# One-hot tables of a graph network: ScalarE scales three of eight weight columns, ahead of its reads

## The chip, the cores and the metric

The kernel runs on one core of one Trainium2 chip. The metric is the device time of one execution in microseconds; the lower, the better. An engine here means one of TensorE (PE in the rows; its weight loads are PEld), VectorE (DVE), ScalarE (ACT), GpSimd (POOL) and SyncE (SP); each works through its own instructions in their order and meets the others through semaphores.

## The reference, cut to what matters

A residual stack over 3125 nodes with 256 features: four pairs of a graph layer and a feed-forward layer, each on the layer norm of what came before. The change touches none of the layers' arithmetic, only how two tables are built which the third and the fourth graph layer use. The edges are fixed (`src`, `dst`, 103125 of them, sorted by `dst`) and so are their weights:

```
x = x + _L2_gnn_ref(_layernorm(x), edge_index, L2_gnn_W, L2_gnn_b, L2_gnn_a, 3125)
...
x = x + _L3_gnn_ref(_layernorm(x), edge_weight, L3_gnn_W, L3_gnn_b, src, dst)
...
def _L3_gnn_ref(h, sym_norm, W, b, src, dst):
    hw = jnp.matmul(h, W)
    msg = hw[src] * sym_norm[:, None]
    agg = jax.ops.segment_sum(msg, dst, num_segments=n_nodes)
    return jax.nn.relu(agg + b)
```

The kernel turns these gathers and sums over edges into dense products. One table holds for each pair of nodes how many edges join them (the counts, for the third graph layer), the other the sum of the weights of these edges (for the fourth).

## The kernel before, in words

`build_program` calls one phase after another; each allocates its buffers and semaphores, runs its own block on every engine and ends at a barrier. The change lies in `table_phase`, the phase that fills the two tables, about 500 us in the middle of the execution.

The nodes are cut into 25 tiles of 128, and one empty tile is added, so that there are 13 **pairs** of tiles. Each node has 64 slots for its edges, so a pair has 2 x 64 slots, laid on the 128 partitions. For each slot three numbers are kept: the low seven bits of the neighbour's index (`low_c`), its high bits, which are its tile (`high_c`, shifted by 25 for the second tile of the pair), and the edge's weight (`w_c`).

A pair is worked in 16 **portions** (`CHUNKS`) of eight nodes each (`CHUNK`). For a portion VectorE makes, in `build`, a one-hot matrix of the low bits (`hot`, line 2488: 8 x 128 columns), a one-hot matrix of the high bits (the first half of `spread`, line 2486: 8 x 50 columns) and the same times the weight (the second half of `spread`, line 2490: 8 x 50). Line 2489 is a drain between the compares and the multiplication, which reads what they wrote. `hot` and `spread` have four buffers (`AHEAD`): line 2485 makes VectorE wait until TensorE has summed the portion four before.

TensorE, in `sum_pairs`, multiplies for each of the eight nodes `hot` by `spread` (line 2516): 128 x 100 numbers, counts and weights side by side, in one of two PSUM buffers (`p_pair`). It waits for VectorE's portion (`hot_ready`) and for ScalarE to have read the portion two before (`pairs_read`). ScalarE, in `read`, copies the counts into a bf16 slab (line 2538) and the weights into an fp32 slab (line 2539).

After the 16 portions of a pair TensorE turns the count slab, 50 blocks of 128 x 128 in seven groups (line 2522), into one of two PSUM buffers (`p_turn`), and ScalarE copies each group out as part of `count_row` (line 2545); TensorE may begin a third group when the first is copied. Only then does TensorE go on: it turns the slots of the pair after the next (line 2504) and sums the first portion of the next pair. VectorE meanwhile opens the next pair (lines 2472 to 2480: three short copies out of PSUM and a drain) and goes on building portions as far as the four buffers allow. SyncE stores the weight slab after a pair's reads and the count rows after the turns (lines 2429 and 2432), while GpSimd gathers rows for a later layer in the first pairs.

The pairs run in a loop of six rounds with two pairs each, and a thirteenth pair behind it (`all_pairs`). Every engine goes through it by itself; the order on each is that of the code:

```
for c in range(CHUNKS):
    act.wait_ge(pairs_summed, i * CHUNKS + (c + (AHEAD + 1)))
    ...
act.wait_ge(row_stored, i * 16 + 16)
for t in range(TURNS):
    act.wait_ge(row_turned, i * TURNS + (t + 1))
```

Of the kernel before, what the change touches and what calls it, by code (L numbers as in the profile page):

```python
# [15 lines left out]
ALU = mybir.AluOpType  # L16
ACT = mybir.ActivationFunctionType
AX = mybir.AxisListType

P = 128  # L20
# [2344 lines left out]
def table_phase(nc, name, a, slots, count_rows, weight_slabs, xt_dram, left, right_rows):  # L2365
# [5 lines left out]
    HALF = CHUNK // 2  # L2371
    AHEAD = 4
    TURNS = -(-BOTH // CHUNK)
    with ExitStack() as ctx:
# [7 lines left out]
        high_c = s.sb("high_c", [P, P])  # L2382
        w_c = s.sb("w_c", [P, P])
        hot = [s.sb(f"hot{b}", [P, CHUNK, P]) for b in range(AHEAD)]
# [15 lines left out]
        slots_turned = s.sem("slots_turned")  # L2400
        slots_read = s.sem("slots_read")
        hot_ready = s.sem("hot_ready")
        pairs_summed = s.sem("pairs_summed")
        pairs_read = s.sem("pairs_read")
# [13 lines left out]
        with nc.Block() as block:  # L2418
# [38 lines left out]
            def _(dve):  # L2457
# [7 lines left out]
                def across_tiles(v, n, m):  # L2465
                    return v.rearrange("p (n a) -> p n a", a=1).to_broadcast([P, n, m])
# [7 lines left out]
                def build(i, v):  # L2474
                    dve.wait_ge(slots_turned, i + 1)
                    pick(i + 1)
                    dve.tensor_copy(low_c[:], p_slot[:, 0:P])
                    dve.tensor_scalar(high_c[:], p_slot[:, P:2 * P], second[:, 0:1], None, ALU.add)
                    dve.tensor_copy(w_c[:], p_slot[:, 2 * P:3 * P])
                    dve.drain().then_inc(slots_read, 1)  # L2480
                    for c in range(CHUNKS):
                        at = slice(c * CHUNK, (c + 1) * CHUNK)
                        to = spread[c % AHEAD]

                        dve.wait_ge(pairs_summed, i * CHUNKS + (c + 1))
                        dve.tensor_tensor(to[:, :, 0:BOTH], across_tiles(high_c[:, at], CHUNK, BOTH), counting(CHUNK, BOTH),
                                          ALU.is_equal)
                        dve.tensor_tensor(hot[c % AHEAD][:], across_tiles(low_c[:, at], CHUNK, P), counting(CHUNK, P), ALU.is_equal)  # L2488
                        dve.drain()
                        dve.tensor_tensor(to[:, :, BOTH:2 * BOTH], to[:, :, 0:BOTH], across_tiles(w_c[:, at], CHUNK, BOTH),  # L2490
                                          ALU.mult).then_inc(hot_ready, 1)
                    dve.drain()
# [5 lines left out]
            def _(pe):  # L2498
# [9 lines left out]
                def sum_pairs(i, v):  # L2508
                    pe.wait_ge(slots_read, i + 1)
                    turn_slots(i + 1)  # L2510
                    for c in range(CHUNKS):
                        pe.wait_ge(hot_ready, i * CHUNKS + (c + 1))
                        pe.wait_ge(pairs_read, i * CHUNKS + (c + 1))
                        for r in range(CHUNK):
# [14 lines left out]
            @block.scalar  # L2529
            def _(act):  # L2530
                def read(i, v):

                    act.wait_ge(slab_stored, i * 16 + 16)
                    for c in range(CHUNKS):
                        act.wait_ge(pairs_summed, i * CHUNKS + (c + (AHEAD + 1)))
                        at = slice(c * CHUNK, (c + 1) * CHUNK)
                        of = p_pair[c % 2][:, :, 0:HALF * 2 * BOTH].rearrange("p b (r n) -> p n b r", r=HALF)
                        act.activation(count_slab[:, :, at].rearrange("p n (b r) -> p n b r", b=2), of[:, 0:BOTH], ACT.Copy)
                        act.activation(weight_slab[v][:, :, at].rearrange("p n (b r) -> p n b r", b=2),
                                       of[:, BOTH:2 * BOTH], ACT.Copy).then_inc(pairs_read, 1)  # L2540
                    act.wait_ge(row_stored, i * 16 + 16)
                    for t in range(TURNS):
# [4 lines left out]

                act.sem_inc(pairs_read, 2)
                all_pairs(act, read)

# [414 lines left out]
```

## Time and profile before

| what | value |
|---|---|
| median of 3 runs | 4476.58 us (4467.7 to 4478.12) |
| the profiled execution's own time | 4475.12 us |
| its span | 4473.6 us |
| busy: TensorE, VectorE, GpSimd, ScalarE | 3039.9 (68%), 2546.9 (57%), 1428.2 (32%), 1119.1 us (25%) |
| mean granted TensorE clock | 0.83 of full speed |
| the tables' first portion starts, last count rows start | 2097.37 us, 2601.59 us |

The shares are means over a dozen phases with different limits. Within the tables the picture is another one than over the span, so the rows further down are of that stretch. A row of the order of time says when an instruction (or a run of equal ones) started, how long it took, on which engine and line, what it wrote and read, and in brackets how long its engine had stood idle and which engine's work ended the wait; `issue` there stands for a wait that the profile can't name.

### The profile page before, as it was taken

To read this page: it belongs to the slowest core of one execution; us is meant where nothing else is said; L and a number is where in the kernel's file an instruction comes from. 1 tells how busy PE (TensorE), PEld (TensorE's weight loads), DVE (VectorE), ACT (ScalarE), POOL (GpSimd) and SP (SyncE) were. 2 spreads that over 40 slices of the span, in tenths; PEclk is the share of its full clock that TensorE was granted. 3 is DMA by queue.
4 is the path that set the end of the run, shared out by engine and by line. 5 is a ranking of instruction groups with operands and counts; after the bars stand their busy time and mean duration, and the time that the engine had idled before them with its cause. 6 is when DMAs were issued, how large, how long until landed. Compare 5 with 4: busy or idle time off the path is not lost. (4 is left out here: it accounts for less than half of the span.)

```text
span 4473.6 us, 49630 instructions
## 1 busy us (share of the span) xinstructions
PE 3039.9 (68%) x14277; PEld 2259.8 (51%) x14277; DVE 2546.9 (57%) x4638; ACT 1119.1 (25%) x2246; POOL 1428.2 (32%) x1393
## 2 busy tenths in 40 slices
PE   4334554555545454866888859999948995599598
PEld 2111211111111133645888847777738884588487
DVE  7468777777777744435999961111135665233343
ACT  1111111111111111221555533333315551000122
POOL 4666666666666525443500000000000000001243
PEclk8667677777777676987999969999978997799799
DMA  2466666666666562442544350000055443555333
GB/s 92 150 191 200 195 196 195 195 199 194 195 194 198 165 207 87 68 85 59 224 176 170 159 189 21 12 12 12 6 102 166 143 132 108 194 191 175 106 64 54
DMA packets 289833, 613.00 MB, mean 137 GB/s; under 512 B 52204, under 2 KB 195696, under 8 KB 279760
## 3 DMA queue, kind: packets, MB, share of 16 engines
q0 software_dynamic: 105584, 294.01, 24.5%
q1 hardware_dynamic: 166800, 267.12, 17.5%
q10 hardware_dynamic: 17360, 50.80, 3.8%
q8 instruction: 43, 0.70, 0.1%
q14 instruction: 46, 0.38, 0.0%
HBM read 437.46 MB, written 176.95 MB: 137 GB/s over the span
## 5 line engine op out<-in xcount | busy, mean ns | idle before, releaser
L2047 PE MATMUL gnn_p_msg<-gnn_msg,gnn_ident 128*128 128x512 f32 x928 | 660.5, 878 | 761.8 <-issue 426.9
L2000 POOL DMA_INDIRECT gnn_got<-kv,gnn_index x928 | 881.1, 949 | 445.6 <-issue 308.5
L2047 PEld LDWEIGHTS gnn_p_msg<-gnn_msg,gnn_ident 128*128 128x128 f32 x928 | 254.7, 288 | 1167.2 <-issue 1167.2
L2516 PE MATMUL tables_p_pair<-tables_spread,tables_hot 128*128 128x100 f32 x3328 | 396.2, 278 | 18.1 <-DVE tables_spread L2490 16.1
L2516 PEld LDWEIGHTS tables_p_pair<-tables_spread,tables_hot 128*128 128x128 f32 x3328 | 381.8, 193 | 32.0 <-DVE tables_spread L2490 28.6
L2121 DVE TENSOR_TENSOR gnn_prod<-gnn_got,gnn_p_both 128x2048 f32<-128x2048 f32 x116 | 265.4, 2288 | 213.0 <-issue 145.8
L737 DVE SCALAR_TENSOR_TENSOR ffn_acc<-ffn_pC,ffn_gates,ffn_acc 128x256 f32<-128x256 f32 x200 | 88.9, 481 | 395.2 <-PE ffn_pC L588 395.2
L2797 PE MATMUL gnn_p_sum<-gnn_hs,gnn_edge 128*128 x2500 | 288.3, 278 | 35.3 <-DVE gnn_edge L2827 35.0
L2797 PEld LDWEIGHTS gnn_p_sum<-gnn_hs,gnn_edge 128*128 128x128 f32 x2500 | 285.5, 194 | 39.4 <-issue 39.2
L2135 DVE TENSOR_TENSOR gnn_msg<-gnn_got,gnn_p_both 128x2048 f32<-128x2048 f32 x116 | 264.7, 2281 | 69.4 <-issue 36.5
L1141 PE MATMUL ffn_pA<-ffn_hw,ffn_slabs 128*128 128x256 f32 x1250 | 275.0, 382 | 33.1 <-DMA ffn_beta<-in_L_ffn_beta 33.1
L508 ACT ACTIVATE ffn_h<-ffn_pA,ffn_hb,ffn_hs 128x384 f32<-128x384 f32 (+1 forms) x320 | 197.4, 617 | 352.5 <-PE ffn_pA L558 352.5
L2124 DVE TENSOR_REDUCE gnn_score<-gnn_prod 128x64 f32<-128x2112 f32 x116 | 272.9, 2353 | 8.5
L1141 PEld LDWEIGHTS ffn_pA<-ffn_hw,ffn_slabs 128*128 128x128 f32 x1250 | 238.1, 191 | 65.7 <-DMA ffn_beta<-in_L_ffn_beta 33.5
L2827 DVE SCALAR_TENSOR_TENSOR gnn_edge<-gnn_steep,gnn_cell 128x1152 f32<-128x1152 f32 (+1 forms) x150 | 190.5, 1270 | 130.2 <-PE gnn_p_sum L2797 81.0
L2488 DVE TENSOR_TENSOR tables_hot<-tables_low_c,tables_iota 128x1024 f32<-128x1024 f32 x208 | 253.5, 1219 | 0.0
L1030 POOL DMA_INDIRECT by_expert<-ffn_xn,ffn_place_i x100 | 97.7, 977 | 373.0 <-DVEq L1312 339.9
L2773 ACT ACTIVATE gnn_steep<-gnn_number,gnn_minus 128x1152 f32<-128x1152 f32 (+1 forms) x150 | 177.4, 1185 | 149.4 <-DVEq L2829 113.8
L148 POOL MEMSET h_epsb<- 128x1 f32 x1 | 0.1, 98 | 633.7 <-POOLq L51 633.7
L588 PE MATMUL ffn_pC<-ffn_wc,ffn_h 128*128 128x256 f32 x800 | 190.1, 395 | 3.9 <-DVE ffn_acc L726 3.9
L558 PE MATMUL ffn_pA<-ffn_all_xT,ffn_wa 128*128 x640 | 181.8, 438 | 0.0
L558 PE MATMUL ffn_pA<-ffn_h,ffn_wb 128*128 128x384 f32 (+1 forms) x640 | 178.8, 432 | 0.0
(417 smaller groups left out, 4606.6 us busy)
## 6 DMA issues: line engine op xcount, KB each, us to landing
weight_table<-tables_weight_slab SPq DMA_DIRECT2D x13, 3200.0 KB
count_table<-tables_count_row SPq DMA_DIRECT2D x13, 3200.0 KB
ffn_slabs<-weight_table SPq DMA_DIRECT2D x25, 1600.0 KB
gnn_cell<-count_table ACTq DMA_DIRECT2D x50, 576.0 KB, 3.8
state<-gnn_out SPq DMA_DIRECT2D x116, 136.0 KB
ffn_xs<-by_expert SPq DMA_DIRECT2D x60, 260.0 KB, 3.4
gnn_got<-kv,gnn_index POOLq DMA_INDIRECT x928
ffn_x<-x SPq DMA_DIRECT2D x20, 640.0 KB, 5.5
```

The source lines that it names most:

```text
L508: act.activation(to[:, m, t0 * P:t1 * P], pA[:, j % 4, 0:(t1 - t0) * P], hidden_act[layer][0], bias=hb[layer][:, e, m:m + 1], scale=scale) ...
L558: last = nc.tensor.matmul(pA[:, j % 4, 0:(t1 - t0) * P], w[:, e, k, m * P:(m + 1) * P], h1[:, k, t0 * P:t1 * P] if layer else all_xT[:, k, ...
L1141: last = nc.tensor.matmul(pA[j % 2][:, 0:F], slabs[:, j % SLABS, b * P:(b + 1) * P], hw[:, b, :], start=(b == 0), stop=(b == TILES - 1))
L2000: pool.indirect_dma_start(out=got[k][:, r, :], out_offset=None, in_=kv_dram, in_offset=rows_at(index[k][:, r:r + 1])).then_inc(gathered[k] ...
L2047: last = nc.tensor.matmul(p_msg[k][:], ident[:], msg[k][:, r:r + 2].rearrange("p r h d -> p (r h d)"), start=(r == 0), stop=(r == R - 2))
L2121: dve.tensor_tensor(prod[v][:, :, :, 0:HD], keys, over(p_q[v], wide, "p (a h d) -> p a h d", a=1, h=HEADS), ALU.mult)
L2124: dve.tensor_reduce(score[v][:, 0:R, :].rearrange("p r h -> p (r h)"), prod[v][:].rearrange("p r h d -> p (r h) d"), AX.X, ALU.add)
L2135: dve.tensor_tensor(msg[k][:], values, over(p_weight[v], wide, "p (r h a) -> p r h a", h=HEADS, a=1), ALU.mult).then_inc(released[k], 1)
L2488: dve.tensor_tensor(hot[c % AHEAD][:], across_tiles(low_c[:, at], CHUNK, P), counting(CHUNK, P), ALU.is_equal)
L2516: last = nc.tensor.matmul(at, hot[c % AHEAD][:, r, :], spread[c % AHEAD][:, r, :], start=True, stop=True)
L2797: last = nc.tensor.matmul(p_sum[:, to:to + C], of[:, b * P:(b + 1) * P], rhs.rearrange("p a d -> p (a d)"), start=False, stop=False)
L2827: dve.scalar_tensor_tensor(edge[v][:, 0:w], steep[v][:, 0:w], 1.0, cell[k][:, 0:w], ALU.min, ALU.mult).then_inc(edge_ready, 1)
```

## The change

ScalarE takes over three of the eight weight columns of each portion (`SCALED`): for each it writes the 50 one-hot columns times the weight, with the weight as a scale operand of one number per partition. VectorE multiplies the other five. A new semaphore, signalled by VectorE's drain, tells ScalarE that the one-hots are there (`ones_ready`), and another tells TensorE that ScalarE's columns are (`scaled`). ScalarE scales portion c + 2 ahead of reading portion c; the first two portions of the next pair it scales behind the pair's last read and ahead of the count rows. The weights' column has two buffers, one for each pair in turn, since ScalarE may still read the one while VectorE fills the other.

```diff
@@ table_phase
+    SCALED = 3
...
-        w_c = s.sb("w_c", [P, P])
+        w_c = [s.sb(f"w_c{v}", [P, P]) for v in range(2)]
...
+        ones_ready = s.sem("ones_ready")
         hot_ready = s.sem("hot_ready")
+        scaled = s.sem("scaled")
...
-                    dve.tensor_copy(w_c[:], p_slot[:, 2 * P:3 * P])
+                    dve.tensor_copy(w_c[v][:], p_slot[:, 2 * P:3 * P])
...
-                        dve.drain()
-                        dve.tensor_tensor(to[:, :, BOTH:2 * BOTH], to[:, :, 0:BOTH], across_tiles(w_c[:, at], CHUNK, BOTH),
-                                          ALU.mult).then_inc(hot_ready, 1)
+                        dve.drain().then_inc(ones_ready, 1)
+                        own = slice(c * CHUNK + SCALED, (c + 1) * CHUNK)
+                        dve.tensor_tensor(to[:, SCALED:, BOTH:2 * BOTH], to[:, SCALED:, 0:BOTH],
+                                          across_tiles(w_c[v][:, own], CHUNK - SCALED, BOTH), ALU.mult).then_inc(hot_ready, 1)
...
                         pe.wait_ge(hot_ready, i * CHUNKS + (c + 1))
+                        pe.wait_ge(scaled, i * CHUNKS + (c + 1))
...
+                def scale(i, v, c):
+
+                    act.wait_ge(ones_ready, i * CHUNKS + (c + 1))
+                    for r in range(SCALED):
+                        of = spread[c % AHEAD][:, r]
+                        last = act.activation(of[:, BOTH:2 * BOTH], of[:, 0:BOTH], ACT.Copy,
+                                              scale=w_c[v][:, c * CHUNK + r:c * CHUNK + r + 1])
+                    last.then_inc(scaled, 1)
+
                 def read(i, v):
 
                     act.wait_ge(slab_stored, i * 16 + 16)
                     for c in range(CHUNKS):
+                        if c + 2 < CHUNKS:
+                            scale(i, v, c + 2)
                         act.wait_ge(pairs_summed, i * CHUNKS + (c + (AHEAD + 1)))
...
+                    if not (isinstance(i, int) and i == PAIRS - 1):
+                        scale(i + 1, 1 - v, 0)
+                        scale(i + 1, 1 - v, 1)
                     act.wait_ge(row_stored, i * 16 + 16)
...
                 act.sem_inc(pairs_read, 2)
+                scale(0, 0, 0)
+                scale(0, 0, 1)
                 all_pairs(act, read)
```

How the instructions stand now is to be seen at two places. The first is the change of pair on ScalarE, before the change: the reads of the pair's last two portions (lines 2538 and 2539), and then at once the count rows (line 2545).

```order
L2538 ACTIVATE tables_count_slab<-tables_p_pair0 128x50x8
L2539 ACTIVATE tables_weight_slab0<-tables_p_pair0 128x50x8
L2535 REGISTER_ALU
L2538 ACTIVATE tables_count_slab<-tables_p_pair1 128x50x8
L2539 ACTIVATE tables_weight_slab0<-tables_p_pair1 128x50x8
L2543 ISA
L2545 ACTIVATE tables_count_row<-tables_p_turn0 128x1024
L2543 REGISTER_ALU
L2545 ACTIVATE tables_count_row<-tables_p_turn1 128x1024
```

Here the first count row follows the last read with nothing but its own wait between.

The same place on ScalarE with the change: the reads are now lines 2554 and 2555, the scalings line 2541, the count rows line 2564; `w_c1` is the next pair's column of weights.

```order
L2554 ACTIVATE tables_count_slab<-tables_p_pair0 128x50x8
L2555 ACTIVATE tables_weight_slab0<-tables_p_pair0 128x50x8
L2551 REGISTER_ALU
L2554 ACTIVATE tables_count_slab<-tables_p_pair1 128x50x8
L2555 ACTIVATE tables_weight_slab0<-tables_p_pair1 128x50x8
L2538 ISA
L2541 ACTIVATE tables_spread0<-tables_spread0,tables_w_c1 128x50 x3
L2538 REGISTER_ALU
L2541 ACTIVATE tables_spread1<-tables_spread1,tables_w_c1 128x50 x3
L2562 ISA
L2564 ACTIVATE tables_count_row<-tables_p_turn0 128x1024
```

Six scalings, with two waits for VectorE's portions of the next pair, have moved in between the last read and the first count row.

The second place is VectorE at the opening of a pair and its first portion, with the change; the compares are now lines 2489 and 2491, the multiplication line 2494.

```order
L2475 COPY tables_picked<-slots 128x384
L2480 COPY tables_low_c<-tables_p_slot 128x128
L2481 TENSOR_SCALAR tables_high_c<-tables_p_slot,tables_second 128x128
L2482 COPY tables_w_c<-tables_p_slot 128x128
L2488 ISA
L2489 TENSOR_TENSOR tables_spread<-tables_high_c,tables_iota 128x8x50
L2491 TENSOR_TENSOR tables_hot<-tables_low_c,tables_iota 128x1024
L2494 TENSOR_TENSOR tables_spread<-tables_spread,tables_w_c 128x5x50
```

The order on VectorE is what it was; only the multiplication has shrunk from 8 x 50 to 5 x 50 columns.

## Rows read from the trace of the kernel before

**Rows 1.** Busy time, granted clock, DMA share and GB/s of single pairs, read to read.

```profile
core 0: us, PE busy (x) PEld busy (x) DVE busy (x) ACT busy (x) POOL busy (x), PEclk, DMA share, GB/s
2135.90:2174.24 38.34, 34.19 (x309) 32.17 (x309) 36.19 (x53) 20.25 (x39) 32.55 (x20) 1.00 0.64 239
...
2251.39:2290.19 38.80, 34.38 (x309) 32.20 (x309) 36.93 (x53) 20.26 (x40) 0.00 (x0) 1.00 0.40 169
...
2328.51:2367.68 39.17, 35.61 (x309) 33.20 (x309) 36.91 (x53) 20.59 (x39) 0.00 (x0) 0.96 0.40 167
...
2444.79:2483.70 38.91, 35.43 (x309) 33.27 (x309) 36.15 (x53) 20.51 (x39) 0.00 (x0) 0.96 0.40 168
...
2560.82:2599.92 39.10, 35.63 (x309) 33.30 (x309) 34.77 (x48) 20.53 (x39) 0.00 (x0) 0.96 0.40 168
```

**Rows 2.** Order of time on VectorE: end of pair 0, then pair 3 into pair 4.

```profile
2133.22 0.58 DVE L2490 TENSOR_TENSOR tables_spread<-tables_spread,tables_w_c 128x400 f32<-128x400 f32 x1
...
2135.50 0.64 DVE L2486 TENSOR_TENSOR tables_spread<-tables_high_c,tables_iota 128x400 f32<-128x400 f32 x1 [0.20 <-issue]
...
2221.93 0.58 DVE L2486 TENSOR_TENSOR tables_spread<-tables_high_c,tables_iota 128x400 f32<-128x400 f32 x1
...
2246.91 0.57 DVE L2486 TENSOR_TENSOR tables_spread<-tables_high_c,tables_iota 128x400 f32<-128x400 f32 x1
...
2248.69 0.58 DVE L2490 TENSOR_TENSOR tables_spread<-tables_spread,tables_w_c 128x400 f32<-128x400 f32 x1
...
2251.35 0.58 DVE L2486 TENSOR_TENSOR tables_spread<-tables_high_c,tables_iota 128x400 f32<-128x400 f32 x1 [0.20 <-PE tables_p_pair L2516]
2251.85 1.22 DVE L2488 TENSOR_TENSOR tables_hot<-tables_low_c,tables_iota 128x1024 f32<-128x1024 f32 x1
2253.14 0.57 DVE L2490 TENSOR_TENSOR tables_spread<-tables_spread,tables_w_c 128x400 f32<-128x400 f32 x1
...
2260.73 0.58 DVE L2486 TENSOR_TENSOR tables_spread<-tables_high_c,tables_iota 128x400 f32<-128x400 f32 x1 [0.20 <-PE tables_p_pair L2516]
```

**Rows 3.** Order of time on TensorE and ScalarE at two changes of pair.

```profile
2214.75 5.88 ACT L2545 ACTIVATE tables_count_row<-tables_p_turn 128x1024 f32<-128x1024 bf16 x7 [0.79 <-PE tables_p_turn L2522]
...
2219.96 20.04 PE L2516 MATMUL tables_p_pair<-tables_spread,tables_hot 128*128 128x100 f32 x176
...
2249.32 2.03 PE L2516 MATMUL tables_p_pair<-tables_spread,tables_hot 128*128 128x100 f32 x16 [0.24 <-DVE tables_spread L2490]
...
2251.79 0.50 ACT L2539 ACTIVATE tables_weight_slab<-tables_p_pair 128x400 f32<-128x400 f32 x1
...
2252.42 1.06 PE L2522 MATMUL tables_p_turn<-tables_ident,tables_count_slab 128*128 128x128 bf16 x16 [1.07 <-ACT tables_weight_slab L2539]
...
2253.07 5.88 ACT L2545 ACTIVATE tables_count_row<-tables_p_turn 128x1024 f32<-128x1024 bf16 x7 [0.79 <-PE tables_p_turn L2522]
...
2254.15 0.62 PE L2522 MATMUL tables_p_turn<-tables_ident,tables_count_slab 128*128 128x128 bf16 x8 [0.67 <-ACT tables_count_row L2545]
...
2258.76 3.49 PE L2516 MATMUL tables_p_pair<-tables_spread,tables_hot 128*128 128x100 f32 x30
```

**Rows 4.** Groups by line: VectorE's compare of 1024 and its multiplication of 400 elements.

```profile
L2488 DVE TENSOR_TENSOR tables_hot<-tables_low_c,tables_iota 128x1024 f32<-128x1024 f32 x208 | 253.5, 1219 | 0.0
...
L2490 DVE TENSOR_TENSOR tables_spread<-tables_spread,tables_w_c 128x400 f32<-128x400 f32 x208 | 119.8, 576 | 15.4
```

**Rows 5.** Order of time on VectorE in the front phase: a drain that signals stands between.

```profile
65.28 0.19 DVE L1815 SCALAR_TENSOR_TENSOR front_start<-front_rowf,front_within 128x25 f32<-128x25 f32 x1
65.58 0.19 DVE L1817 COPY front_record<-front_node 128x25 int32<-128x25 int32 x1
```

**Rows 6.** Groups by line and shape: ScalarE with none, one and two per-partition operands.

```profile
L1087 ACT ACTIVATE ffn_h<-ffn_pA,ffn_ha 128x256 f32<-128x256 f32 x174 | 82.4, 473 | 321.7 <-PE ffn_pA L1180 321.7
...
L508 ACT ACTIVATE ffn_h<-ffn_pA,ffn_hb,ffn_hs 128x256 f32<-128x256 f32 x160 | 90.1, 563 | 39.7 <-PE ffn_pA L558 39.7
...
L2760 ACT ACTIVATE gnn_fade<-gnn_h 128x50 f32<-128x50 f32 x1 | 0.2, 246 | 10.4 <-DMA gnn_h<-h 10.4
```

## The prediction

> **What bounds the kernel now.** I read the page's shares first (no engine is busy throughout, so an average over stages decides nothing), then the costliest groups, which name the stage, then a table of one stretch per pair, and last the order of time at two changes of pair. The change touches only the stage that builds the tables, 13 pairs long. In it VectorE is the fullest engine: in a pair of 38.34 us it is busy 36.19, TensorE 34.19, ScalarE 20.25 [rows 1]. So the pair looks bound by VectorE, with ScalarE half empty. The order of time says more. VectorE makes one portion (a chunk) every 2.27 us: eleven of them lie between the starts 2221.93 and 2246.91 [rows 2]. But at 2260.73, the fifth portion of the next pair, it waits 0.20 us for TensorE: four buffers are full and TensorE has summed none of the new pair yet [rows 2]. TensorE is late there because it turns the count slab first, and those turns are paced by ScalarE's count rows, which begin at 2253.07; TensorE's first portion begins 5.69 us later [rows 3]. Two chains thus end almost together: VectorE's portions, and last sum, reads, count rows, first sum of the next pair. A gain on the first is worth only what the second leaves.
>
> **The change part by part.**
>
> VectorE's multiplication goes from 400 to 250 elements. 400 take 576 ns, 1024 take 1219 [rows 4], 1.03 ns per element, so 150 fewer save 0.155 us a portion.
>
> The drain between compares and multiplication now sends a signal. The plain drain leaves 0.07 us (2251.85 + 1.22 to 2253.14 [rows 2]); a drain that signals, with nothing waited for behind it, leaves 0.11 (65.28 + 0.19 to 65.58 [rows 5]). Bounds 0 and 0.04; I take 0.03, since the one row of this very kind gives the upper end, in rounded numbers. The portion becomes 2.271 - 0.155 + 0.03 = 2.146 us. The Trainium skill, page "VectorE: DVE Perf Modes", section "The DRAIN you can't avoid", says that a semaphore after each operation costs nothing extra. By that rule the 0.03 falls away and the end sum below is about 5 us lower, 4489 us.
>
> ScalarE gets three scalings of 50 columns with the weight as a per-partition operand. 50 columns without such an operand take 246 ns, and a second operand of this kind adds 563 - 473 = 90 ns [rows 6]: 0.336 us each. The reads of a portion overlap by 0.10 (the second starts at 2251.79, ends 0.50 later, and the sum before them ended at 2251.35 [rows 3]: 0.94 for two of 0.50, with the hand-over). I take 0.236 us from start to start, 0.71 for three; without overlap it would be 1.0. ScalarE has room for it in mid-pair: 0.94 + 0.71 is below 2.146. The extra column buffer and TensorE's third wait cost nothing that a row shows: the copy of the weights is there before too, and TensorE waits for a value that comes within the time of the other two except as told now.
>
> What matters is where the scalings stand in ScalarE's order. Those of portions 0 and 1 of the next pair stand **ahead of the seven count rows**. They wait for VectorE's compares of portion 1 of that pair, and behind them wait the rows, TensorE's turns, its first sum, and from that VectorE's fifth portion: a ring. Round it, from TensorE's first portion of a pair to its first of the next:
> - first sum until VectorE's fifth portion starts, 2258.76 to 2260.73 [rows 2, 3]: 1.97
> - twelve portions of 2.146: 25.75
> - VectorE's opening of the pair: 2248.69 to 2251.35 is 2.66 where the loop turns back, 2133.22 to 2135.50 is 2.28 otherwise [rows 2]; less the 0.48 that separates two portions anyway (2.27 less the 1.79 from 2251.35 to 2253.14): 2.18 or 1.80
> - portion 0: 2.15
> - the compares of portion 1, 2251.35 to 2253.07 [rows 2], with the 0.03: 1.75
> - hand-over, 0.05 (2248.69 + 0.58 [rows 2] to 2249.32 [rows 3]), and three scalings: 0.76
> - from the first count row to TensorE's next first portion: 5.69, or 2214.75 to 2219.96, 5.21 [rows 3].
>
> The sum is 40.25 us where the loop turns back and 39.39 otherwise, 39.82 in the mean. Before, twelve pairs lie between 2135.90 and 2599.92 [rows 1]: 38.67 each. VectorE by itself would now need only 16 x 2.146 + 1.99 = 36.33, so it will stand some 3.5 us in each pair and the ring sets the pace. Twelve changes of pair x 1.15 = **+13.8 us**. The first pair is no full round, and the last has no scalings ahead of its rows; both differ by a few tenths, dropped.
>
> The granted clock: in three of the twelve pairs before the mean clock is 0.96, the first and last of them with 39.17 and 39.10 us against 38.80, and one with 38.91 against 38.34 [rows 1], so a fall costs 0.30 to 0.57, in the mean 0.41. Before the third turn TensorE stands 0.67 us (2254.15 [rows 3]). Now that stand is longer: its first two turns come 1.07 us after the last sum and take about a microsecond, and the third waits until ScalarE's first row is done. From the ring the last sum ends 1.97 + 23.61 + 1.75 + 0.76 + 0.94 + 0.05 + 2.03 = 31.1 us after the first began, the first row starts at 34.6, the third turn 1.08 behind that: a stand of 2.4 us instead of 0.67. I take it that the clock falls in all twelve; the bounds are none and all. The mean price of 0.41 x 12 gives **+5.0**. (The three falls before are inside the 38.67, so all twelve are counted here.)
>
> Everything else is untouched: the stores come in the same order and their transfers fill 0.40 of the DMA engines [rows 1]; the stages behind start when the tables end.
>
> Sum: +13.8 + 5.0 = +18.8 us on the profiled execution's own 4475.1, so **4494 us**, slower by 0.4%. That execution lies 1.5 us under the median of the runs shown, 4476.6.
>
> **The rivals.**
> - *VectorE's cut is the pair's cut: faster.* If the rows did not hold TensorE back, each pair would go to VectorE's 36.33: 12 x 2.3 = 28 us less, 4447. It decides itself at VectorE's fifth portion: TensorE must have its first sum done before VectorE has spent four portions, 8.6 us. For it speaks the busy table [rows 1]; against it the ring, where portion 0, compares of 1, scalings, rows and first sum take 2.15 + 1.75 + 0.76 + 5.45 + 1.97 = 12.1. It needs that chain 3.5 us shorter. Chance 0.08.
> - *ScalarE's wait ahead of the rows is short: no change.* If the rows start as soon after the last sum as now (1.72 us [rows 3]), the round is 31.1 + 1.72 + 5.45 = 38.3 us, 4471; with half of the wait left, about 4481. It needs compares that are done earlier than the ring says. Chance 0.20.
> - *The clock falls and stays down through the first sum.* At the lower of its two levels, 1.2 instead of 2.4 GHz, the 1.97 us at the head of the ring can double; twelve of these are 24 us, 4517 for all and 4506 for half. For it speaks the longer stand; against it that before, the clock was back ahead of the sums in the pairs where it fell. The Trainium skill, page "TensorE: Matmul & The Clock Gate", section "Why this matters for your kernels", advises to leave TensorE no idle gaps between bursts of matmuls, as the clock else falls back; this change lengthens just such a gap. Three falls in twelve shorter gaps agree with it in kind. Chance 0.12.
>
> **How the numbers follow.** My forecast has the remaining 0.60. Its lower bounds (free signal, -5.0, and no falls at all, -5.0) give 4484; scalings without overlap add 12 x 0.3 = 3.6. A measurement of this kernel can tell some 0.3%, 13 us, from no change, so about a quarter of the forecast (0.15) would show as no change, with the second rival 0.35; slower is 0.45 + 0.12 = 0.57, faster 0.08. The range goes from 4479, which takes in most of the second rival's half waits, to 4511, which takes in half of the third; the faster rival is left out.
>
> **What would show it.** Right: the multiplication near 0.42 us and 624 scalings near 0.33; VectorE waiting for TensorE at the fifth portion some 3.5 us in each pair; ScalarE's scalings of portion 1 released by VectorE's compares, the rows right behind; pairs of about 40 us. Wrong: pairs of 36 to 37 us with VectorE hardly waiting (the ring was opened somewhere), a count row that starts within 2 us of the last sum, or a multiplication still at 0.58. The clock's part is wrong if the mean clock of most pairs stays at 1.00.

## The result, and the profile after

The changed kernel takes 4533.3 us (median of 7 runs, 4519.8 to 4535.7), the kernel before 4474.8 on the same chip (8 runs): ratio 1.0126, 95% interval 1.0114 to 1.0137. The forecast was 4494, slower by 0.4%. The sign is right; the loss is three times the forecast one, above the range. The profiled execution took 4533.5 us, its span is 4532.0 against 4473.6 before.

First the parts of the change that can be priced by themselves, in the costliest groups of the tables stage of the changed kernel (line, operation, count, busy time, mean ns, idle time before them and what ended it):

```profile
L2491 DVE TENSOR_TENSOR tables_hot<-tables_low_c,tables_iota 128x1024 f32<-128x1024 f32 x208 | 253.4, 1218 | 0.0
L2541 ACT ACTIVATE tables_spread<-tables_spread,tables_w_c 128x50 f32<-128x50 f32 x624 | 164.0, 329 | 103.7 <-DVEq L2492 103.7
L2489 DVE TENSOR_TENSOR tables_spread<-tables_high_c,tables_iota 128x400 f32<-128x400 f32 x208 | 118.8, 571 | 82.9 <-PE tables_p_pair L2521 56.7 <-DMA ffn_wc<-in_L_ffn_expert_w 19.6 <-issue 6.5
...
L2494 DVE TENSOR_TENSOR tables_spread<-tables_spread,tables_w_c 128x250 f32<-128x250 f32 x208 | 87.3, 420 | 24.7
```

The multiplication fell from 576 [rows 4] to 420 ns, the scalings take 329 ns; 0.42 and 0.33 were forecast. New is the idle time: VectorE stands 82.9 us ahead of its first compare (L2489). "DMA ffn_wc" names a transfer of another stage: the releaser was not found there.

Second, one stretch per pair, here from the slots' turn at the head of one pair to the next (busy time of each engine, granted clock, DMA share, GB/s):

```profile
core 0: us, PE busy (x) PEld busy (x) DVE busy (x) ACT busy (x) POOL busy (x), PEclk, DMA share, GB/s
2097.30:2146.40 49.10, 40.36 (x313) 36.79 (x314) 43.48 (x68) 31.82 (x92) 38.61 (x23) 0.85 0.38 109
2146.40:2214.30 67.90, 45.36 (x311) 43.00 (x309) 34.82 (x52) 31.42 (x88) 27.89 (x28) 0.68 0.45 164
2214.30:2256.20 41.90, 37.22 (x310) 35.26 (x311) 34.03 (x52) 30.70 (x88) 0.00 (x0) 0.91 0.36 150
...
2339.00:2379.60 40.60, 35.55 (x311) 33.02 (x309) 34.02 (x52) 31.83 (x88) 0.00 (x0) 0.96 0.41 172
...
2461.80:2501.70 39.90, 35.03 (x310) 32.99 (x310) 34.03 (x52) 31.02 (x88) 0.00 (x0) 0.97 0.37 156
...
2584.80:2626.30 41.50, 37.17 (x312) 34.77 (x310) 34.03 (x52) 31.72 (x88) 0.00 (x0) 0.92 0.38 159
```

There are two losses, not one. The ten pairs from 2214.30 to 2626.30 take 41.2 us each, 2.5 more than the 38.67 before and 1.4 more than the forecast 39.8. And pair 1 (the second row) takes 67.9, where nothing unusual was forecast. Ten times 2.5, 29.2 for pair 1 and 1.5 for the stretch ahead of it (46.7 us from the head of pair 0 to that of pair 1, 45.1 before) make 56 of the span's 58.4 us; the other 2.4 lie ahead of the tables, whose first turn of slots starts at 2097.28 instead of 2094.93.

Third, an ordinary change of pair in order of time:

```profile
2248.50 0.57 DVE L2489 TENSOR_TENSOR tables_spread<-tables_high_c,tables_iota 128x400 f32<-128x400 f32 x1
2248.99 1.22 DVE L2491 TENSOR_TENSOR tables_hot<-tables_low_c,tables_iota 128x1024 f32<-128x1024 f32 x1
2250.32 0.42 DVE L2494 TENSOR_TENSOR tables_spread<-tables_spread,tables_w_c 128x250 f32<-128x250 f32 x1
...
2258.76 0.58 DVE L2489 TENSOR_TENSOR tables_spread<-tables_high_c,tables_iota 128x400 f32<-128x400 f32 x1 [3.70 <-PE tables_p_pair L2521]
...
2250.27 0.79 ACT L2541 ACTIVATE tables_spread<-tables_spread,tables_w_c 128x50 f32<-128x50 f32 x3 [0.79 <-DVEq L2492]
2250.96 3.74 ACT L2564 ACTIVATE tables_count_row<-tables_p_turn 128x1024 f32<-128x1024 bf16 x4
...
2245.87 2.00 PE L2521 MATMUL tables_p_pair<-tables_spread,tables_hot 128*128 128x100 f32 x16 [0.16 <-ACT tables_weight_slab L2555]
...
2252.02 0.62 PE L2527 MATMUL tables_p_turn<-tables_ident,tables_count_slab 128*128 128x128 bf16 x8 [2.02 <-ACT tables_count_row L2564]
...
2253.84 1.95 PE L2527 MATMUL tables_p_turn<-tables_ident,tables_count_slab 128*128 128x128 bf16 x16 [0.23 <-ACT tables_count_row L2564]
...
2298.10 6.06 PE L2521 MATMUL tables_p_pair<-tables_spread,tables_hot 128*128 128x100 f32 x40
...
2301.52 0.51 ACT L2554 ACTIVATE tables_count_slab<-tables_p_pair 128x400 bf16<-128x400 f32 x1 [2.87 <-PE tables_p_pair L2521]
```

The ring is there as forecast. The scalings of portion 1 (2250.27) wait for VectorE's compares, which end at 2250.21; the count rows follow at 2250.96, 3.09 us after the last sum (2247.87) instead of 1.72; TensorE stands 2.02 us before its third turn; VectorE stands 3.70 us at its fifth portion. New is what the clock does behind that stand: two turns of 1.95 us together (8 matmuls took 0.62 before [rows 3]), and at the next change a first sum of a pair that begins at 2298.10 and is read only at 2301.52: 3.42 us instead of 1.97.

Last, pair 1, ScalarE's reads, TensorE's sums and GpSimd's gathers:

```profile
2154.06 0.50 ACT L2554 ACTIVATE tables_count_slab<-tables_p_pair 128x400 bf16<-128x400 f32 x1 [3.26 <-PE tables_p_pair L2521]
...
2176.23 0.50 ACT L2554 ACTIVATE tables_count_slab<-tables_p_pair 128x400 bf16<-128x400 f32 x1 [11.89 <-DMA ffn_wc<-in_L_ffn_expert_w]
...
2185.45 0.50 ACT L2554 ACTIVATE tables_count_slab<-tables_p_pair 128x400 bf16<-128x400 f32 x1 [7.65 <-DMA ffn_wc<-in_L_ffn_expert_w]
...
2147.01 5.75 PE L2521 MATMUL tables_p_pair<-tables_spread,tables_hot 128*128 128x100 f32 x48
2155.10 7.35 PE L2521 MATMUL tables_p_pair<-tables_spread,tables_hot 128*128 128x100 f32 x32 [2.34 <-ACT tables_weight_slab L2555]
2163.82 3.71 PE L2521 MATMUL tables_p_pair<-tables_spread,tables_hot 128*128 128x100 f32 x16 [1.37 <-issue]
2177.28 3.71 PE L2521 MATMUL tables_p_pair<-tables_spread,tables_hot 128*128 128x100 f32 x16 [9.75 <-issue]
...
2143.35 1.85 POOL L2455 DMA_INDIRECT right<-xt,tables_right_at  x1 [0.30 <-issue]
...
2169.47 0.95 POOL L2455 DMA_INDIRECT left<-xt,tables_left_at  x1 [0.30 <-issue]
2170.72 0.95 POOL L2455 DMA_INDIRECT right<-xt,tables_right_at  x1 [0.30 <-issue]
...
2181.57 0.95 POOL L2455 DMA_INDIRECT right<-xt,tables_right_at  x1 [0.30 <-issue]
```

A portion is 16 matmul records here. The records of portions 3 and 4 end at 2162.45, and portion 4 is read at 2176.23, 13.8 us later; portion 5 ends at 2167.53 and is read at 2185.45, 17.9 later. ScalarE stood idle meanwhile (11.89 and 7.65 us), and VectorE started at the same instants. So the sums stand in the records as done, and the signal that they are done arrives late. (The profile models the ends of matmuls; but portion 5 starts at 2163.82 on the same engine, so portion 4 was issued 12 us ahead of its read.) The gathers, which need nothing of this, went out every 1.25 us instead of every 2.16, and the late signals end with them.

The load on the DMA engines does not go with it. Five microseconds of the stall, and then five of pair 1 before, where no signal is late (granted clock, DMA share and GB/s stand last):

```profile
2170.00:2175.00 5.00, 0.00 (x0) 0.00 (x0) 0.00 (x0) 0.00 (x0) 3.78 (x5) 0.50 0.39 103
```

```profile
2146.00:2151.00 5.00, 5.00 (x47) 5.00 (x47) 4.85 (x7) 2.65 (x6) 4.09 (x4) 1.00 1.02 418
```

### The profile page after: what moved, and what is told of

Same layout as the page of the kernel before. It is cut to its first block and busy times, and to the rows that moved or that the text cites. A ratio compares the mean times of both kernels' runs of the same rounds, so it can differ in the third digit from the quotient of the medians.

```text
span 4532.0 us, 50302 instructions
## 1 busy us (share of the span) xinstructions
PE 3089.4 (68%) x14277; PEld 2297.8 (51%) x14277; DVE 2515.2 (55%) x4638; ACT 1260.1 (28%) x2870; POOL 1407.4 (31%) x1393
## 5 line engine op out<-in xcount | busy, mean ns | idle before, releaser
L2047 PE MATMUL gnn_p_msg<-gnn_msg,gnn_ident 128*128 128x512 f32 x928 | 670.7, 890 | 749.3 <-issue 420.3
L2521 PE MATMUL tables_p_pair<-tables_spread,tables_hot 128*128 128x100 f32 x3328 | 412.5, 284 | 33.3 <-ACT tables_weight_slab L2555 20.1
L2521 PEld LDWEIGHTS tables_p_pair<-tables_spread,tables_hot 128*128 128x128 f32 x3328 | 399.4, 200 | 46.8 <-issue 44.6
L2818 PEld LDWEIGHTS gnn_p_sum<-gnn_hs,gnn_edge 128*128 128x128 f32 x2500 | 287.1, 195 | 37.9 <-issue 37.4
L2135 DVE TENSOR_TENSOR gnn_msg<-gnn_got,gnn_p_both 128x2048 f32<-128x2048 f32 x116 | 264.7, 2282 | 68.2 <-ACT gnn_p_both L2028 40.3
L2541 ACT ACTIVATE tables_spread<-tables_spread,tables_w_c 128x50 f32<-128x50 f32 x624 | 164.0, 329 | 103.7 <-DVEq L2492 103.7
```

The lines of the kernel that those rows point to most:

```text
L2047: last = nc.tensor.matmul(p_msg[k][:], ident[:], msg[k][:, r:r + 2].rearrange("p r h d -> p (r h d)"), start=(r == 0), stop=(r == R - 2))
L2135: dve.tensor_tensor(msg[k][:], values, over(p_weight[v], wide, "p (r h a) -> p r h a", h=HEADS, a=1), ALU.mult).then_inc(released[k], 1)
L2521: last = nc.tensor.matmul(at, hot[c % AHEAD][:, r, :], spread[c % AHEAD][:, r, :], start=True, stop=True)
L2818: last = nc.tensor.matmul(p_sum[:, to:to + C], of[:, b * P:(b + 1) * P], rhs.rearrange("p a d -> p (a d)"), start=False, stop=False)
```

## The experiments

Two questions: what made pair 1 long, and whether the 2.5 us of each other pair are the ring and the clock. The edits are against the changed kernel, if nothing else is said; every ratio is against the kernel before on the same chip.

**Gathers late.** Ahead of the loop of gathers:

```diff
+ pool.wait_ge(pairs_summed, AHEAD + 4 * CHUNKS)
```

> The changed kernel; GpSimd begins its fifty gathers of neighbours' rows only when TensorE has summed the portions of the first four pairs. Theory G (the 27 us that pair 1 lost come from the gathers, which GpSimd issues every 1.25 us where VectorE stands, and with which TensorE's signals come late): pair 1 takes 40 to 42 us like the others, and the kernel 4503 to 4510 us, unless the same happens again from the fifth pair on (VectorE stands there too, 3 to 6 us a pair, so up to 27 us may come back, visible there). Theory C (the first round of the loop waits for its code, and the gathers only happen to run then): pair 1 still takes some 67 us, and the kernel 4528 to 4536.

Measured: 4573.1 us, ratio 1.0179 (1.0162 to 1.0196). Single pairs:

```profile
2153.90:2195.70 41.80, 36.60 (x312) 34.23 (x310) 34.10 (x52) 31.60 (x88) 0.00 (x0) 0.91 0.40 167
...
2279.90:2373.10 93.20, 41.81 (x310) 39.86 (x311) 34.56 (x52) 30.64 (x88) 43.82 (x45) 0.66 0.40 138
2373.10:2415.80 42.70, 37.68 (x312) 35.25 (x310) 34.01 (x52) 31.68 (x88) 0.00 (x0) 0.91 0.39 165
```

Pair 1 is ordinary now, and the fifth pair takes 93.2: the stall went with the gathers and is larger, since 45 of them are left for that pair instead of 28. Code loading in the loop's first round (theory C) has fallen; I had taken "may come back" far too lightly.

**Scalings behind the rows.**

```diff
-                    if not (isinstance(i, int) and i == PAIRS - 1):
-                        scale(i + 1, 1 - v, 0)
-                        scale(i + 1, 1 - v, 1)
                     act.wait_ge(row_stored, i * 16 + 16)
                     for t in range(TURNS):
                         ...
+                    if not (isinstance(i, int) and i == PAIRS - 1):
+                        scale(i + 1, 1 - v, 0)
+                        scale(i + 1, 1 - v, 1)
```

> The changed kernel; ScalarE's scalings of portions 0 and 1 of the next pair stand behind the seven count rows instead of ahead of them. Ring theory (the rows are held by the scalings, and these by VectorE's compares): the first count row starts within 2 us of the last sum again, TensorE's stand before its third turn falls back to about 0.7 us, and the later pairs take 39.0 to 39.6 us instead of 41.0; that is 16 to 22 us less. With the stall in pair 1 as it is: 4511 to 4518 us. If that stall hangs on VectorE's standing it shrinks too, down to 4485. Rival (the rows' place is not what holds the pair, ScalarE's extra work is): pairs stay at 41 us and the kernel at 4528 to 4536.

Measured: 4537.6 us, ratio 1.0098 (1.0065 to 1.0131). The first row starts 1.72 us after the last sum and the stand before the third turn is 0.67 again, as the ring says; but pairs take 40.4 and 41.3 us, not 39.0 to 39.6. Moving the scalings moved the wait: now TensorE's first sum waits for them behind the rows. Nor does the clock stay up: 0.96 in most pairs. In the profiled execution pair 1 takes 46.4 us; the times spread from 4512 to 4556, which would fit a stall that differs between executions; one was profiled. Putting these two scalings on the other side of the rows is no cure.

**Both edits together** (gathers late, scalings behind the rows).

> The changed kernel with both edits: scalings of the next pair behind the count rows, gathers from the fifth pair on. If the ring and the stall in pair 1 are the whole loss and independent: 4484 to 4492 us, pairs of 39.0 to 39.6. If the stall is code loading: 4511 to 4518. VectorE's cut would show as a gain (below 4470) only if the first sum of a pair no longer holds VectorE's fifth portion.

Measured: 4557.9 us, ratio 1.0132 (1.0097 to 1.0167). The fifth pair takes 95.1 us, the others 40.4 to 42.0. Both expectations missed, for the reasons of the two runs above.

**A control: gathers late in the kernel before.**

> The kernel before with the gathers from the fifth pair on: a control. If the gathers cost the stage nothing there, within 3 us of 4475. If their issue also slows VectorE or TensorE's signals a little in the first three pairs, the same comes back in the pairs where they then run, so no change either. If the first round of the loop is slowed by gathers beside code loading: up to 5 us faster.

Measured: 4487.5 us, ratio 1.0002 (0.9973 to 1.0032); no pair after the first over 39.1 us. So late gathers alone cost nothing in the median and in the profiled execution: where VectorE hardly stands, they go out slowly and no stall begins. Nine of the ten times lie between 4481.6 and 4493.3; the tenth is 4547.9, some 60 us more, and was not profiled. Whether a stall began there, no trace shows.

**Paced gathers.** If the stall feeds itself, it needs gathers that go on while signals fail to come. So each gather waits for three more sums:

```diff
-                    for to, at in ((left, left_at), (right_rows, right_at)):
+                    for n, (to, at) in enumerate(((left, left_at), (right_rows, right_at))):
+                        pool.wait_ge(pairs_summed, AHEAD + 3 * (2 * k + n) + 1)
```

> The changed kernel; GpSimd starts one gather for every three portions that TensorE has summed, instead of one behind the other, so they are spread over nine pairs and none can start while TensorE's signals fail to come. Theory F (a loop that feeds itself: VectorE stands, so the gathers go out every 1.25 us instead of 2.16, at that rate TensorE's signals come late, and VectorE stands on): no pair takes more than 43 us, the first ones included; the kernel is 27 us (24 to 30) better than the changed one, so 0.6 to 0.8 percent slower than the kernel before. Rival (single gathers hold a signal up too): the same loss in slices, pairs of 42 to 45 us while gathers last, and 1.0 to 1.3 percent slower.

Measured: 4533.9 us on a chip where the kernel before takes 4501.7: ratio 1.0069 (1.0055 to 1.0082), no pair after the first over 41.7 us. The stall is gone, and with it 0.0057 of the ratio, some 26 us. What is left, 0.7%, is the ring and the clock.

**Paced gathers and a busy TensorE.**

```diff
+        p_idle = s.ps("p_idle", [P, 1024], bf16)
...
+                        if t == 2:
+                            for _ in range(24):
+                                nc.tensor.transpose(p_idle[:, 0:P], ident16[:], ident16[:])
                         pe.wait_ge(row_read, i * TURNS + max(t, 1))
```

> As the paced one, and TensorE does 24 transposes of the identity into a bank that nobody reads, ahead of its wait for the third turn, so that it stands shorter there. If the longer stand ahead of the third turn is what lowers the clock for the rest of the turns and the first sum: first sum near 2 us in all pairs instead of 3.6 in about half of them, count rows at 5.9 us, pairs of 39.8 to 40.2 us, 10 to 14 us less than the paced one, 0.35 to 0.5 percent slower than before. If the clock falls for another stand (the wait for the last reads, or none that this fills): like the paced one within 4 us.

Measured: 4516.5 us, ratio 1.0029 (1.0018 to 1.0041), 17 us less than the paced one. Pairs of the paced kernel, then of this one:

```profile
2212.70:2254.30 41.60, 37.12 (x310) 35.01 (x311) 34.03 (x52) 30.46 (x88) 5.99 (x5) 0.91 0.40 160
2254.30:2294.90 40.60, 35.52 (x311) 32.99 (x309) 34.03 (x52) 31.86 (x88) 6.95 (x6) 0.96 0.47 183
...
sum 245.60, PE 216.68 PEld 203.09 DVE 204.20 ACT 187.20 POOL 37.62; mean PE 36.11 PEld 33.85 DVE 34.03 ACT 31.20 POOL 6.27
```

```profile
2210.00:2249.60 39.60, 35.67 (x334) 33.69 (x335) 34.02 (x52) 30.60 (x88) 5.98 (x5) 1.00 0.45 177
2249.60:2289.80 40.20, 35.68 (x335) 33.52 (x333) 34.03 (x52) 31.33 (x88) 6.95 (x6) 1.00 0.46 181
...
sum 199.10, PE 178.24 PEld 167.99 DVE 170.15 ACT 154.43 POOL 31.64; mean PE 35.65 PEld 33.60 DVE 34.03 ACT 30.89 POOL 6.33
```

Six pairs of the paced kernel take 245.60 us, 40.93 each. With TensorE kept busy the clock stays at 1.00, and the pairs take 39.5 and 40.3 us in turn, 39.90 in the mean of the two kinds (the five windows hold three of the short kind): the forecast round of the ring, 39.39 and 40.25, without the clock. So the two parts are separated: the ring costs 1.23 us a pair (39.90 less 38.67), the clock 1.0 here and 1.3 in the changed kernel (41.2).

**Is it the change that stalls?** The kernel before, gathers from the fifth pair on, and a longer wait of VectorE:

```diff
-                        dve.wait_ge(pairs_summed, i * CHUNKS + (c + 1))
+                        dve.wait_ge(pairs_summed, i * CHUNKS + (c + (3 if c == AHEAD else 1)))
```

> The kernel before, without anything of the change: the gathers begin with the fifth pair, and VectorE's fifth portion of each pair waits until TensorE has summed three portions of the pair instead of one, so that VectorE stands some 4 us in each pair. Theory F: pairs without gathers take some 42 to 43 us, and the fifth pair, where the gathers run, 80 to 95, as with the changed kernel. Rival (the stall needs something that the change brought: ScalarE's scalings ahead of the reads, TensorE's third wait, the signal at the drain): the fifth pair is like the others, within 3 us.

Measured: 4547.1 us in one execution; pairs of 42 to 43 us, the fifth with 43.0. No stall, so the theory failed as I had put it. But one signal in that pair did come 2.9 us late, while VectorE, let go for three portions at once, still had work; it went on, the gathers slowed to 1.97 us, and the next signals were prompt. The theory needs a further condition: VectorE must come to stand again at the next signal. Hence, again with nothing of the change and with the gathers from the fifth pair on, two buffers of one-hots in the kernel before, so that each signal frees it for one portion only:

```diff
-    AHEAD = 4
+    AHEAD = 2
```

> The kernel before, nothing of the change, with two buffers of one-hots instead of four, and the gathers from the fifth pair on. VectorE's third portion of a pair then waits for TensorE's first sum, some 4.5 us in each pair, and each sum frees it for one portion only (in the run with the wait for three sums one late signal, 2.9 us, came while VectorE still had two portions to do). Theory F: pairs without gathers near 43 us, the fifth pair 75 to 95 us with TensorE's signals many microseconds late; the kernel 2.0 to 2.4 percent slower than before. Rival (the stall needs the scalings, the third wait or the signal of the change): the fifth pair within 3 us of the others, 1.1 to 1.5 percent slower.

Measured: 4605.4 us, ratio 1.0251 (1.0229 to 1.0274). The windows of the fourth to the sixth pair, then reads, sums and gathers of the fifth:

```profile
2262.20:2305.50 43.30, 36.32 (x311) 32.79 (x311) 36.53 (x52) 20.82 (x40) 5.29 (x4) 1.00 0.36 147
2305.50:2406.70 101.20, 41.97 (x310) 38.54 (x310) 36.93 (x52) 19.75 (x40) 44.12 (x47) 0.68 0.39 132
2406.70:2450.40 43.70, 37.49 (x312) 33.76 (x310) 36.52 (x52) 20.89 (x40) 0.00 (x0) 0.96 0.38 159
```

```profile
2362.81 0.50 ACT L2539 ACTIVATE tables_count_slab<-tables_p_pair 128x400 bf16<-128x400 f32 x1 [39.71 <-issue]
...
2311.84 2.72 PE L2517 MATMUL tables_p_pair<-tables_spread,tables_hot 128*128 128x100 f32 x16 [2.21 <-issue]
2324.61 3.74 PE L2517 MATMUL tables_p_pair<-tables_spread,tables_hot 128*128 128x100 f32 x16 [10.05 <-issue]
...
2362.69 0.94 POOL L2453 DMA_INDIRECT right<-xt,tables_right_at  x1 [0.30 <-issue]
```

The stall is there in full, 101.2 us against 43.3, without scalings, third wait or signal. A sum recorded from 2311.84 to 2314.56 is read at 2362.81, when the last gather goes out (2362.69). So the stall needs none of these three; what this kernel and the changed one share is that VectorE stands, and is freed for one portion at a time, while gathers go out.

**Nothing ahead of the rows.** Paced gathers; VectorE multiplies the first two portions of a pair whole, and ScalarE scales portion c+2 behind its reads of portion c:

```diff
+    WHOLE = 2
+                        first = SCALED if c >= WHOLE else 0
-                        own = slice(c * CHUNK + SCALED, (c + 1) * CHUNK)
+                        own = slice(c * CHUNK + first, (c + 1) * CHUNK)
...
-                        pe.wait_ge(scaled, i * CHUNKS + (c + 1))
+                        if c >= WHOLE:
+                            pe.wait_ge(scaled, i * (CHUNKS - WHOLE) + (c + 1 - WHOLE))
...
-                        if c + 2 < CHUNKS:
-                            scale(i, v, c + 2)
                         act.wait_ge(pairs_summed, i * CHUNKS + (c + (AHEAD + 1)))
                         ...
+                        if c + 2 < CHUNKS:
+                            scale(i, v, c + 2)
-                    if not (isinstance(i, int) and i == PAIRS - 1):
-                        scale(i + 1, 1 - v, 0)
-                        scale(i + 1, 1 - v, 1)
```

> The paced one, with VectorE multiplying all eight columns of the first two portions of a pair, so that no scaling stands ahead of the count rows, and with ScalarE's scaling of portion c+2 behind its reads of portion c instead of ahead of them. By the ring the round is 1.97 + 11 x 2.157 + 2.2 + 2.0 + 1.72 + 5.45 = 37.1 us, with 0.3 for the later scalings 37.4, against 38.67 before: 12 to 19 us faster than the kernel before (0.3 to 0.4 percent) if the clock stays as before, no change if it falls in each pair with the first sum at half clock (+1.6). Rival (VectorE's share or ScalarE's load, not the order of ScalarE's work, sets the pair): pairs of 40 us and more, slower than before.

Measured: 4491.9 us against 4501.7, ratio 0.9971 (0.9959 to 0.9983): faster than both kernels. Pairs of it:

```profile
2285.50:2322.80 37.30, 34.12 (x310) 32.40 (x310) 34.26 (x53) 29.43 (x82) 6.21 (x5) 1.00 0.49 197
2322.80:2360.50 37.70, 34.26 (x311) 32.37 (x309) 34.37 (x54) 30.32 (x82) 6.78 (x5) 1.00 0.49 197
```

37.5 us each, as the round of 37.4 says, and the clock stays at 1.00. VectorE's fifth portion waits 0.54 to 0.64 us.

**The same without the pacing.**

> The version with two whole portions and the scalings behind the reads, with the gathers one behind the other as in the changed kernel. VectorE stands only some 0.6 us in a pair. If so short a stand starts no stall: pairs of 37.3 to 37.8 throughout and 0.25 to 0.4 percent faster than before, as with paced gathers. If any stand starts it: pair 1 takes 45 to 65 us, and the kernel is 0.0 to 0.4 percent slower than before.

Measured: ratio 0.9981 (0.9968 to 0.9995); pair 1 takes 39.1 us, later pairs 37.3 to 38.4. VectorE waits 2.08 us at the fifth portion of pair 1, 1.0 to 1.3 in the next three pairs and 0.54 to 0.89 behind them; pair 1 is 1.3 us longer than in the paced version, and the stall does not run away. Against the paced version the intervals overlap.

**The same, paced, with the scaling ahead of the reads again.**

> Paced gathers and two whole portions, but the scaling of portion c+2 ahead of the reads of portion c, as the change has it. The last sum of a pair then starts some 1.0 us later behind VectorE's last portion (it waits for reads that stand behind compares and scalings of that portion), so pairs of 38.2 to 38.6 us instead of 37.5: 8 to 13 us worse than with the scaling behind the reads, within 0.15 percent of the kernel before. Rival (only the scalings ahead of the rows mattered): as fast as with the scaling behind the reads, within 3 us, 0.25 to 0.35 percent faster than before.

Measured: ratio 0.9989 (0.9978 to 1.0001), pairs of 38.2 and 38.6 us. So the order within ScalarE's portion is worth 0.8 us a pair: TensorE needs the reads of portion c for portion c+2, and they stood behind VectorE's compares of portion c+2. The scalings behind the rows had the reads in this place too, which their expectation left out; that this is the rest of their miss is argued, not shown.

**The signal alone.** The kernel before, with a semaphore that nobody waits for:

```diff
-                        dve.drain()
+                        dve.drain().then_inc(ones_ready, 1)
```

> The kernel before with one edit: the drain between compares and multiplication adds to a semaphore that nobody waits for. If the signal costs what the rows of the changed kernel suggest (0.12 us from the compare's end to the multiplication instead of 0.07): portions of 2.31 instead of 2.27 us, 208 of them 8 us, 6 to 9 us slower (0.13 to 0.2 percent). By the rule that a semaphore after an operation costs nothing extra: portions stay at 2.27 us and the time within 2 us.

Measured: 4514.3 us (4494.9 to 4532.1), ratio 1.0053 (1.0030 to 1.0075). The end of pair 1 and VectorE in pair 2 of the profiled execution:

```profile
2189.85 2.03 PE L2517 MATMUL tables_p_pair<-tables_spread,tables_hot 128*128 128x100 f32 x16 [0.35 <-DVE tables_spread L2491]
...
2193.58 0.50 ACT L2539 ACTIVATE tables_count_slab<-tables_p_pair 128x400 bf16<-128x400 f32 x1 [3.14 <-DMA ffn_wc<-in_L_ffn_expert_w]
...
2191.60 0.94 POOL L2453 DMA_INDIRECT right<-xt,tables_right_at  x1 [0.30 <-issue]
...
2204.12 0.58 DVE L2487 TENSOR_TENSOR tables_spread<-tables_high_c,tables_iota 128x400 f32<-128x400 f32 x1 [2.85 <-PE tables_p_pair L2517]
2206.44 0.57 DVE L2487 TENSOR_TENSOR tables_spread<-tables_high_c,tables_iota 128x400 f32<-128x400 f32 x1
...
2229.59 0.57 DVE L2487 TENSOR_TENSOR tables_spread<-tables_high_c,tables_iota 128x400 f32<-128x400 f32 x1
```

Ten portions in 23.15 us, 2.315 each instead of 2.271: the signal costs 0.044 us, 9 us over 208 portions. That is the expected price, but by the ratio the kernel lost 24. In this execution, the fastest of the seven, pair 1 takes 42.8 us: its last sum, recorded until 2191.88, is read 1.70 us later, after four gathers that went out 1.25 us apart, and VectorE then stands 2.85 us at the fifth portion of pair 2. So a late signal came here with nothing of the change but the signal at the drain. The runs spread over 37 us; the rest of the loss would fit a stall that begins in some executions, but only this one was profiled, so that stays argued.

## Why the prediction was right and wrong

- *Multiplication, scalings, drain*: right. Portions follow each other at 2.16 us where 2.146 was forecast. The signal at the drain takes 0.044 us, not 0.03, just above the upper bound of 0.04. The Trainium skill, page "VectorE: DVE Perf Modes", section "The DRAIN you can't avoid", tells of a row of copies in which a semaphore behind each cost nothing extra; here, on a drain, the two runs say otherwise, and the measurement decides.
- *The ring*: right, in its steps and its size. Scalings released by VectorE's compares, rows right behind, VectorE standing 3.4 us and more in each pair; 40.25 and 39.39 us a round forecast, 40.3 and 39.5 measured where the clock was kept up. That the gap is only 0.1 is partly luck: portions of 2.16 add 0.2 round the ring, and scalings and rows take 0.1 less than forecast.
- *The clock*: the term was mis-sized, +5.0 forecast, 12 to 16 measured (1.0 to 1.3 us in each of twelve changes). I took the price of a fall from three falls before, in which the clock was back ahead of the sums. With a stand of 2 us it stays down through some of the rows and, in about half of the pairs, through the first sum: VectorE's wait at the fifth portion is 4.9 to 6.2 us in five of eleven pairs and 3.4 to 3.8 in the others. The rival with chance 0.12 came true in those five. The Trainium skill, page "TensorE: Matmul & The Clock Gate", section "Why this matters for your kernels", advises against idle gaps between bursts of matmuls; with the gap filled the clock was 1.00 in all five windows, which agrees.
- *The faster rival and the rival without change* fell in the changed kernel: the rows did wait, 3.09 us after the last sum where 1.72 was the rival's condition, and VectorE stood 3.4 us and more. What the faster one asked for, a shorter chain, was had by two whole portions and the other order, which gave 37.5 us a pair.
- *"Everything else is untouched"*: this step failed, and it is the larger miss. Pair 1 took 67.9 us where 40 was forecast. The gathers had been left out, since the change does not touch them and nothing waits for them within the stage. But where VectorE stands, as I did forecast, they go out faster, and while they did TensorE's signals came late and VectorE stood on. Pacing them brought 26 us back.

Ring and clock at 1.23 and 1.3 us in eleven rounds (pair 1 and the ten behind it) are 28 us, the stall is 27 (67.9 less 41.2), the stretch ahead of pair 1 gives 1.5: 56 us, which is what the tables took longer.

## What to carry to other kernels

When a forecast says that an engine will stand, ask not only who waits for it but who runs faster while it stands; a background transfer whose issue was held down by a busy VectorE is no constant. Bind background gathers to the progress of the work beside them, as a wait per gather does, so that they can't feed a stall. And work that is moved to a half empty in-order engine must not wait, ahead of that engine's other work, for something of the next round: giving VectorE two whole portions and putting the scalings behind the reads turned 0.7% slower into 0.3% faster, with paced gathers in both.

## What was not expected of the hardware

A gather takes GpSimd 0.95 us where VectorE stands, and mostly 1.85 to 2.01 where VectorE works; in the run with the signal alone one gather of 0.95 us (from 2187.85) lies beside a compare, which took 1.28 us instead of 1.22. The Trainium skill, page "SBUF — State Buffer", section "SBUF: two separate sides", tells of a port pair that VectorE and GpSimd lock against each other, so that descriptors of GpSimd's transfers can't be written while certain operations of VectorE run. The two durations agree with that in kind; that it is this lock, no run here shows.

While gathers went out every 1.25 us, TensorE's signals came late: by 14 and 18 us in the changed kernel, by 48 in the one with two buffers, by 1.7 in the one with the signal alone. ScalarE's signals to TensorE stayed prompt (the two reads from 2176.23 on let the next sum start at 2177.28). Late gathers in a kernel whose VectorE hardly stands did nothing in the execution that was profiled, and paced ones did nothing. Whether it is their rate or VectorE's stand that makes the signals late is not separated, and which part of the chip holds them back, no run here shows; both stay open.
